# Modulation rows by DMA from a DRAM scratch, low weight parts in PSUM, and a new order of steps in an adaLN block

## The chip, the cores and the metric

The kernel runs on the eight cores of one Trainium2 chip. Each core computes 4 of 32 batches and has all weights. The time is the device time of the slowest core in microseconds, as the median of three runs.

## What is computed

```python
mod = (silu(c) @ wmod).reshape(B, 6, 1, 256)
sa, ca, ga, sb, cb, gb = mod[:, 0], ..., mod[:, 5]
ga = (2 * (ga >= 0) - 1) * maximum(abs(ga), 0.25)          # gb likewise
h = layernorm(x) * (1 + ca) + sa
x = x + ga * attention(h)     # linear attention, 16 heads of 16; ends in a layernorm with gamma, beta
h = layernorm(x) * (1 + cb) + sb
x = x + gb * ffn(h)           # fp4(h) @ fp4(w_gate).T, fp4(h) @ fp4(w_up).T, silu(gate) * up,
                              # fp4(that) @ fp4(w_down).T
```

x is (32, 512, 256) in float32 and the hidden width is 704. `fp4` rounds blocks of 16 values to a grid of 8 magnitudes with a scale for each block; the weights are rounded on the chip, once for each core.

## The kernel before

Each batch of 512 rows is 4 tiles of 128. A step is written `name:batch:tile`, and one string for each engine in `ORDER` (lines 36 to 152) lists the steps in the order in which that engine runs them. An engine never goes past a waiting step; semaphores tie the engines together. The orders were written by a planner, so that the FFN of one batch runs beside the attention of the next.

The set-up has the weights made while batch 0 passes through attention: four pieces (`w_max`, `w_scale`, `w_invert`, `w_fit`, `w_size`, `w_step`, `w_grid`, `w_fill`) of VectorE, GpSimd and ScalarE work, then `w_turn`, in which TensorE transposes blocks of 128 x 128 into PSUM. Units 0 to 2 are the gate and up weights; ScalarE copies their high part to float32r (line 724) and VectorE subtracts it from PSUM for the low part (line 1006). `idle` (line 1287) is two products nobody reads.

The first products of a batch are `turn_h` (transpose, line 1393), `project_qk` (line 1410) with its pointwise steps on ScalarE, VectorE (line 1029) and GpSimd (line 598), `states`, `fold_v` (line 1449), `turn_r`, `attend` (VectorE line 1073) and `project_o` (lines 1473 to 1479). VectorE and ScalarE then finish the layernorms (`y_stats`, `y_gain`, `y_add`, `x1_stats`), and GpSimd modulates (`modulate`, line 606). The FFN is `turn_tail`, `gate_up` (line 1244), the FP4 steps `h_max` to `h_fill`, `turn_hidden`, `down` (line 1556) and `residual`.

Five rows per batch of 256 values must stand in all 128 partitions: ga times gamma and ga times beta (`g_bc`, used by `y_gain` and by GpSimd's `shift`, line 592), 1 + cb and sb (`ln_bc`, used by `modulate`), and gb (`residual`). They lie in `rows` as a high part in partitions 0 to 3 and a low part from partition 64. `spread_g` (lines 1377 and 726) and `spread_ln` (lines 1482 and 786) multiply them by a selecting matrix into PSUM, from where ScalarE copies them. The gb row travels with x1 in `x1g` and is copied again by `keep` and `keep_late`.

SP starts all loads at once and then x of each next batch (`shift:b:3`) and the stores (`residual`).

Of the kernel before, what the change touches and what calls it, by code (L numbers as in the profile page):

```python
# [5 lines left out]
F32 = mybir.dt.float32  # L6
# [40 lines left out]
        x1_stats:1:1 project_qk:2:1 h_fill:0:1.- project_qk:2:2 project_qk:2:3 x_fit:1:1 shift:2:0 shift:2:1 shift:2:2
        h_fit:0:2.- shift:2:3 h_fill:0:2.- x_fill:1:1 modulate:1:2 modulate:1:3 h_fit:0:3.- stats:3:0 h_fill:0:3.-
        x_fit:1:3 y_stats:2:0 h_fit:1:0.- x_fill:1:3 x1_stats:2:0 y_stats:2:1 modulate:2:0 h_fill:1:0.- modulate:2:1
        project_qk:3:0 h_fit:1:1.- x1_stats:2:1 h_fill:1:1.- project_qk:3:1 modulate:2:2 project_qk:3:2 x_fit:2:1  # L50
        shift:3:0 project_qk:3:3 modulate:2:3 h_fit:1:2.- x_fill:2:1 shift:3:1 h_fill:1:2.- shift:3:2 shift:3:3
# [7 lines left out]
        spread_r:0:0 turn_r:0:0 w_turn:0:0 w_size:0:3 spread_ln:0:0 stats_join:1:0 y_join:0:0 norm:1:0 norm:1:1
        norm:1:2 norm:1:3 y_join:0:1 turn_h:1:0 w_turn:0:1 x1_join:0:0 modulate:0:0 project_qk:1:0 x1_join:0:1  # L60
        w_turn:0:2 project_qk:1:1 project_qk:1:2 project_qk:1:3 spread_g:1:0 w_turn:0:3 modulate:0:1 modulate:0:2
        x_size:0:0 spread_r:1:0 fold_v:1:0 turn_r:1:0 x_size:0:1 turn_tail:-:0.0 keep:0:0 modulate:0:3 gate_up:0:0.0
        w_turn:0:4 x_size:0:2 turn_tail:-:0.1 stats_join:2:0 y_join:1:0 gate_up:0:0.1 norm:2:0 norm:2:1 norm:2:2
        spread_ln:1:0 norm:2:3 h_size:0:0.- x1_join:1:0 y_join:1:1 gate_up:0:1.0 turn_h:2:0 x_size:0:3 modulate:1:0
        gate_up:0:1.1 project_qk:2:0 w_turn:0:5 x1_join:1:1 modulate:1:1 turn_hidden:0:0 project_qk:2:1 keep_late:0:0
        turn_tail:0.0:0.2 project_qk:2:2 h_size:0:1.- project_qk:2:3 gate_up:0:2.0 gate_up:0:2.1 turn_hidden:0:1
        spread_g:2:0 turn_tail:0.1:0.3 x_size:1:1 modulate:1:2 modulate:1:3 fold_v:2:0 spread_r:2:0 gate_up:0:3.0
        h_size:0:2.- gate_up:0:3.1 turn_r:2:0 turn_hidden:0:2 turn_tail:0.2:1.0 gate_up:1:0.0 keep:1:0 h_size:0:3.-
        stats_join:3:0 gate_up:1:0.1 norm:3:0 spread_ln:2:0 norm:3:1 norm:3:2 y_join:2:0 x_size:1:3 norm:3:3
        turn_hidden:0:3 turn_h:3:0 turn_tail:0.3:1.1 h_size:1:0.- x1_join:2:0 y_join:2:1 modulate:2:0 gate_up:1:1.0  # L70
        project_qk:3:0 gate_up:1:1.1 modulate:2:1 project_qk:3:1 x1_join:2:1 project_qk:3:2 turn_hidden:1:0
        h_size:1:1.- turn_tail:1.0:1.2 project_qk:3:3 modulate:2:2 gate_up:1:2.0 turn_hidden:1:1 spread_g:3:0
# [1540 lines left out]
```

## Time and profile before

| | |
|---|---|
| median of 3 runs | 248.93 us (248.85 to 249.74) |
| profiled run | 249.2 us |
| its span, slowest core | 247.5 us (others 244.8 to 246.8) |
| busy on that core | TensorE 231.6, weight loads 202.8, VectorE 200.2, GpSimd 156.6, ScalarE 134.9 us |
| DMA | 10.4 MB, 16 engines busy 12.5% on the main queue |

The views used are the spans of the cores, busy time by window, the timelines of the engines, the groups by line and the DMA issues. "Busy" on TensorE counts the latency of its pipelined products; the distance from one start to the next is what a product costs in a full queue.

### The profile page before, as it was taken

The page shows a single profiled execution, that of the slowest core. Times are in us where ns is not written, and L with a number is a line of the kernel's source. Part 1 is how long each engine was busy: PE and PEld are TensorE (multiplying, and loading weights), DVE is VectorE, ACT ScalarE, POOL GpSimd, SP SyncE. Part 2 cuts the span into 40 slices and gives each one's busy share as a digit, 9 for nine tenths or more (in the row PEclk, how much of TensorE's full clock was granted, in tenths as well). Part 3 has the DMA queues.
Part 4 walks back from the last instruction along what each step waited for, and adds up shares of the span by engine and source line. Part 5 has one row for each costly group of instructions (what it writes and reads, how often), then busy time and mean ns, then how long its engine had stood idle before and what let it go on. Part 6 is the DMA issues. An engine that isn't in the chain of part 4 may idle for free.

```text
span 247.5 us, 5074 instructions; the slowest of 8 cores (244.8 to 247.5 us)
## 1 busy us (share of the span) xinstructions
PE 231.6 (94%) x1694; PEld 202.8 (82%) x1694; DVE 200.2 (81%) x453; ACT 134.9 (55%) x265; POOL 156.6 (63%) x181
## 2 busy tenths in 40 slices
PE   8759997999899999999999999999999899999984
PEld 8643777877679987999899989898999799889963
DVE  0278799999777998888879997987878997986861
ACT  2251753547767687665458895455445426326341
POOL 7333496758877477985875679683656757662350
PEclk9997999999979999999999999999999999999999
DMA  6996000200002000002000002000000200002002
GB/s 153 301 330 252 0 3 13 76 1 1 3 0 87 1 0 3 0 3 87 0 3 0 1 0 89 3 0 1 3 0 1 84 4 0 0 0 87 3 0 89
DMA packets 3491, 10.40 MB, mean 42 GB/s; under 512 B 644, under 2 KB 900, under 8 KB 3208
## 3 DMA queue, kind: packets, MB, share of 16 engines
q1 hardware_dynamic: 3464, 10.06, 12.5%
q8 instruction: 14, 0.23, 0.4%
q14 instruction: 13, 0.11, 0.1%
...
## 4 chain that ended last, share of the span: by engine, by line
PE 58%; issue 9%; DVE 8%; POOL 5%; ACT 3%; POOLq 0%; DVEq 0%; ACTq 0%
PE bank L1244 21%; PE bank L1556 13%; PE bank L1410 7%; PE bank L1479 4%; PE bank L1543 2%; POOL hq L643 2%; PE bank L1449 2%; POOL hq_v L634 2%; PE bank L1476 2%; PE bank L1435 1%; PE bank L1506 1%; PE bank L1514 1%; PE bank L1413 1%; DVE gu_v L1000 1%; ACT xn L738 1%
## 5 line engine op out<-in xcount | busy, mean ns | idle before, releaser
L1244 PE MATMUL bank<-wgu_hi,tailT_hi 128*128 128x352 f32 x128 | 44.2, 345 | 0.2 <-DVE hh L1175 0.2
L1244 PE MATMUL bank<-wgu_lo,tailT_hi 128*128 128x352 f32 x128 | 41.2, 322 | 0.0
L1244 PE MATMUL bank<-wgu_hi,tailT_lo 128*128 128x352 f32 x128 | 41.2, 322 | 0.0
L643 POOL TENSOR_TENSOR hq<-hq_t,hq_ds 128x704 f32<-128x704 f32 (+1 forms) x17 | 22.6, 1330 | 28.1 <-DVE hq_t L1214 28.1
L1556 PE MATMUL bank<-wdn,hqT 128*128 128x256 f32 x128 | 30.3, 380 | 0.0
L634 POOL TENSOR_TENSOR hq_v<-hh,hq_r 128x704 f32<-128x704 f32 (+1 forms) x17 | 22.7, 1337 | 8.9 <-DVE hq_r L1200 8.9
L843 ACT ACTIVATE sg<-bank 128x352 f32<-128x352 f32 x32 | 14.7, 461 | 23.4 <-PE bank L1244 23.3
L1556 PEld LDWEIGHTS bank<-wdn,hqT 128*128 128x128 f32 x128 | 23.9, 190 | 3.0
L1244 PEld LDWEIGHTS bank<-wgu_hi,tailT_hi 128*128 128x128 f32 x128 | 24.0, 188 | 2.0 <-issue 1.0
L1175 DVE TENSOR_TENSOR hh<-sg,bank 128x352 f32<-128x352 f32 x32 | 16.5, 515 | 10.7 <-ACT sg L843 6.7
L1244 PEld LDWEIGHTS bank<-wgu_lo,tailT_hi 128*128 128x128 f32 x128 | 24.1, 188 | 0.4
L1244 PEld LDWEIGHTS bank<-wgu_hi,tailT_lo 128*128 128x128 f32 x128 | 24.0, 188 | 0.0
L1556 PE MATMUL bank<-wdn,tailH 128*128 128x256 f32 x64 | 16.8, 384 | 1.2 <-DVE y_out L1225 1.2
L1479 PE MATMUL bank<-wo,oT_f 128*128 128x256 f32 x64 | 17.2, 392 | 0.0
L519 POOL TENSOR_TENSOR rstd<-ve,half_neg 128x2 f32<-128x2 f32 (+1 forms) x12 | 11.8, 984 | 8.2 <-ACT ve L660 8.1
L1207 DVE SCALAR_TENSOR_TENSOR hq_t<-hq_a,hq_v 128x704 f32<-128x704 f32 (+1 forms) x17 | 14.6, 862 | 2.9 <-ACT hq_a L850 2.8
L850 ACT ACTIVATE hq_a<-hq_v 128x704 f32<-128x704 f32 (+1 forms) x17 | 12.9, 757 | 6.8 <-POOL hq_v L634 6.7
L625 POOL TENSOR_TENSOR xq<-xq_g,xq_ds 128x512 f32<-128x512 f32 (+1 forms) x10 | 9.9, 994 | 8.5 <-DVE xq_g L1158 4.6
L856 ACT ACTIVATE hqT<-bank 128x512 f32<-128x512 f32 x16 | 9.5, 595 | 10.5 <-PE bank L1543 10.4
L1214 DVE SCALAR_TENSOR_TENSOR hq_t<-hq_a,hq_t 128x704 f32<-128x704 f32 (+1 forms) x17 | 15.0, 890 | 0.2
L1183 DVE TENSOR_REDUCE hq_m<-hh 128x44 f32<-128x704 f32 (+1 forms) x17 | 14.2, 837 | 0.4
L831 ACT ACTIVATE tailH<-bank 128x256 f32<-128x256 f32 x16 | 6.1, 382 | 14.5 <-PE bank L1514 12.3
...
## 6 DMA issues: line engine op xcount, KB each, us to landing
x_in<-in_x SPq DMA_DIRECT2D x4, 512.0 KB, 3.6
...
gu_x<-in_gate_up_raw SPq DMA_DIRECT2D x2, 512.0 KB, 10.9
...
m_first<-in_mod_first SPq DMA_DIRECT2D x1, 512.0 KB, 4.7
```

The lines of the kernel that those rows point to most:

```text
L634: pool.tensor_tensor(blocks(hq_v[:, t % 2, c]), blocks(hh[:, t % 2, c]), spread(hq_r[:, t % 2, g]), ALU.mult).then_inc(S["hq_v_ready"], 1)
L643: pool.tensor_tensor(blocks(hq[:, t % 2, c]), blocks(hq_g[:, c]), spread(hq_ds[:, t % 2, g]), ALU.mult).then_inc(S["hq_ready"], 1)
L843: act.activation(sg[:, h], g_bank[:, 0:HALF], ACT.Silu).then_inc(S["sg_ready"], 1)
L850: act.activation(hq_a[:, c], hq_v[:, t % 2, c], ACT.Abs, scale=ROUND_K).then_inc(S["hq_a_ready"], 1)
L1175: dve.tensor_tensor(hh[:, t % 2, h * HALF:(h + 1) * HALF], sg[:, h], u_bank[:, 0:HALF], ALU.mult).then_inc(S["hh_ready"], 1)
L1183: dve.tensor_reduce(out=hq_m[:, g], in_=blocks(hh[:, t % 2, c]), axis=AX.X, op=ALU.max, apply_absolute_value=True).then_inc(S["hq_m_ready" ...
L1207: dve.scalar_tensor_tensor(hq_t[:, c], hq_a[:, c], ROUND_MIN, hq_v[:, t % 2, c], ALU.max, ALU.subtract).then_inc(S["hq_t_ready"], 1)
L1214: dve.scalar_tensor_tensor(hq_g[:, c], hq_a[:, c], ROUND_MIN, hq_t[:, c], ALU.max, ALU.subtract).then_inc(S["hq_g_ready"], 1)
L1244: last = pe.matmul(out_, a, w, start=n == 0, stop=n == len(pairs) - 1)
L1410: pe.matmul(qk_banks[t][:], a, w, start=n == 0, stop=False)
L1479: last = pe.matmul(y, oT_f[:, n, tile], wo[:, n], start=False, stop=n == KC - 1)
L1556: last = pe.matmul(d_bank[:, 0:D], a, wdn[:, j], start=j == DH, stop=j == DH - 1)
```

## The change

The rows that are spread are now written to `values` (4 partitions), stored once in a DRAM scratch, and read back by SP into all partitions: `spread_g` and `spread_ln` become steps of SP, and their parts on TensorE and ScalarE go. `g_bc`, `ln_bc` and `gb_bc` get memory of their own, `x1`, `x1k` and `x1l` lose the gb row, and `split_rows` treats only the row of `project_o`, 256 columns in place of 1536.

In units 0 to 2 the transposes open an accumulation, and a new step `w_low` adds to it the product of minus the identity with the high part, so that PSUM holds the low part; ScalarE copies it out. VectorE's part of `w_turn` goes. A new step `idle_late` (two idle products, five times) is added. All five orders are written anew.

```diff
-        shift:0:3 shift:1:3 shift:2:3 residual:0:3 residual:0:1 residual:1:3 residual:1:1 residual:2:3 residual:2:1
-        residual:3:2 residual:3:1 residual:3:3""",
+        set_rows spread_ln:0:0 spread_g:0:0 shift:0:3 spread_g:1:0 shift:1:3 spread_ln:1:0 spread_g:2:0 shift:2:3
+        residual:0:1 spread_g:3:0 spread_ln:2:0 residual:0:3 spread_ln:3:0 residual:1:1 residual:1:3 residual:2:1
+        residual:2:3 residual:3:2 residual:3:1 residual:3:3""",
...
-        stats:0:0 w_fit:0:0 w_fill:0:0 set_rows project_qk:0:0 w_fit:0:1 project_qk:0:1 w_fit:0:2 project_qk:0:2
-        project_qk:0:3 shift:0:0 shift:0:1 shift:0:2 shift:0:3 w_fit:0:3 w_fill:0:1 stats:1:0 y_stats:0:0 w_fill:0:2
...
+        stats:0:0 w_fit:0:0 w_fill:0:0 set_rows project_qk:0:0 w_fit:0:1 project_qk:0:1 shift:0:0 project_qk:0:2
+        project_qk:0:3 shift:0:1 shift:0:2 shift:0:3 w_fit:0:2 w_fit:0:3 stats:1:0 w_fill:0:1 y_stats:0:0 w_fill:0:2
...
-        fold_v:0:0 invert_qk:0:0 w_step:0:2 fold_v_low:0:0 w_grid:0:1 w_invert:0:3 w_grid:0:2 w_turn:0:0 attend:0:0
-        attend:0:1 stats:1:0 stats_means:1:0 w_step:0:3 w_grid:0:3 y_stats:0:0 y_means:0:0 y_gain:0:0 y_stats:0:1
-        y_means:0:1 y_add:0:0 y_gain:0:1 x1_stats:0:0 turn_h:1:0 x1_means:0:0 y_add:0:1 x1_stats:0:1 w_turn:0:1
...
+        w_step:0:1 w_invert:0:3 fold_v_low:0:0 fold_v:0:0 w_grid:0:1 stats:1:0 attend:0:0 attend:0:1 stats_means:1:0
+        w_step:0:2 w_grid:0:2 w_step:0:3 y_stats:0:0 y_means:0:0 y_gain:0:0 y_stats:0:1 y_means:0:1 y_add:0:0
+        turn_h:1:0 w_grid:0:3 y_gain:0:1 y_add:0:1 project_qk:1:0 x1_stats:0:0 x1_means:0:0 project_qk:1:1
...
-        project_qk:0:3 idle:0:1 idle:0:2 set_v idle:0:3 set_bv states:0:0 spread_g:0:0 idle:0:4 fold_v:0:0 w_turn:0:0
-        idle:0:5 idle:0:6 turn_r:0:0 idle:0:7 attend:0:0 attend:0:1 idle:0:8 idle:0:9 project_o:0:0 project_o:0:1
-        spread_ln:0:0 project_o:0:2 project_o:0:3 turn_h:1:0 idle:0:10 idle:0:11 w_turn:0:1 w_turn:0:2 project_qk:1:0
-        project_qk:1:1 project_qk:1:2 project_qk:1:3 w_turn:0:3 spread_g:1:0 states:1:0 w_turn:0:4 fold_v:1:0
...
+        set_c set_qk turn_h:0:0 set_qk_row set_rows set_v project_qk:0:0 project_qk:0:1 project_qk:0:2 set_bv
+        project_qk:0:3 idle:0:0 idle:0:1 idle:0:2 idle:0:3 states:0:0 w_turn:0:0 fold_v:0:0 idle:0:4 idle:0:5
+        turn_r:0:0 idle:0:6 attend:0:0 attend:0:1 w_low:0:0 idle:0:7 project_o:0:0 project_o:0:1 project_o:0:2
+        project_o:0:3 turn_h:1:0 idle:0:8 idle:0:9 idle:0:10 idle:0:11 w_turn:0:1 project_qk:1:0 w_low:0:1 w_turn:0:2
+        project_qk:1:1 project_qk:1:2 project_qk:1:3 idle_late:0:0 w_turn:0:3 w_low:0:2 idle_late:0:1 states:1:0
+        idle_late:0:2 idle_late:0:3 w_turn:0:4 fold_v:1:0 turn_r:1:0 idle_late:0:4 turn_tail:-:0.0 attend:1:0
+        attend:1:1 gate_up:0:0.0 project_o:1:0 project_o:1:1 gate_up:0:0.1 turn_tail:-:0.1 project_o:1:2 project_o:1:3
...
-        turn_hidden:2:3 down:2:3.1 gate_up:3:1.0 gate_up:3:1.1 down:2:3.0 turn_tail:3.0:3.2 turn_hidden:3:0 down:3:0.1
-        gate_up:3:2.0 gate_up:3:2.1 turn_tail:3.1:3.3 down:3:0.0 gate_up:3:3.0 turn_hidden:3:1 gate_up:3:3.1
...
+        gate_up:3:1.0 gate_up:3:1.1 down:2:3.0 turn_tail:3.0:3.2 gate_up:3:2.0 gate_up:3:2.1 turn_hidden:3:0
+        down:3:0.1 turn_hidden:3:1 turn_tail:3.1:3.3 down:3:0.0 gate_up:3:3.0 gate_up:3:3.1 down:3:1.1 down:3:1.0
...
+            def set_rows(*_):
+
+                sp.wait_ge(U["g_rows_ready"], 2)
+                sp.wait_ge(U["cb_row_ready"], 1)
+                sp.wait_ge(U["sb_row_ready"], 1)
+                sp.wait_ge(U["gb_row_ready"], 1)
+                sp.dma_start(values_kept[:], values[:]).then_inc(U["values_stored"], 16)
+                sp.wait_ge(U["values_stored"], 16)
+
+            def spread_g(b, _):
+
+                reached(sp, "u_ready", b, T, T - 1, T)
+                reached(sp, "xb_ready", b, T, T - 1, T)
+                sp.dma_start(g_bc[:], values_kept[b:b + 1, V_G:V_G + 2 * D].broadcast_to([P, 2 * D])).then_inc(S["g_bc_loaded"], 16)
+
+            def spread_ln(b, _):
+
+                reached(sp, "h2_ready", b, T, T - 1, T)
+                sp.dma_start(ln_bc[:], values_kept[b:b + 1, V_LN:V_LN + 2 * D].broadcast_to([P, 2 * D])).then_inc(S["ln_bc_loaded"], 16)
+                reached(sp, "f_o_ready", b, T, T - 1, 2 * T)
+                sp.dma_start(gb_bc[:, b % 2], values_kept[b:b + 1, V_GB:].broadcast_to([P, D])).then_inc(S["gb_bc_loaded"], 16)
...
-                reached(pool, "g_bc_ready", b, 1, 0)
+                pool.wait_ge(S["g_bc_loaded"], 16 * (b + 1))
...
+            def w_low(_, unit):
+
+                for n, (src, parts) in enumerate(turned(unit)):
+                    act.wait_ge(U["w_low_mm"], turned_before(unit) + n + 1)
+                    act.activation(parts[1], src, ACT.Copy).then_inc(U["w_lo_ready"], 1)
...
-            def w_turn(_, unit):
-
-                for n, (src, (hi, lo)) in enumerate(turned(unit)):
-                    dve.wait_ge(U["w_hi_ready"], turned_before(unit) + n + 1)
-                    dve.tensor_tensor(lo, src, hi.bitcast(F32), ALU.subtract).then_inc(U["w_lo_ready"], 1)
...
+            def idle_late(*_):
+
+                pe.wait_ge(U["w_lo_ready"], turned_before(2))
+                for n in range(2):
+                    pe.matmul(bank[6][:, KC * P:(KC + 1) * P], ident[:], ident[:], start=True, stop=True)
...
+            def w_low(_, unit):
+
+                pe.wait_ge(U["minus_ready"], 1)
+                for n, (dst, parts) in enumerate(turned(unit)):
+                    pe.wait_ge(U["w_hi_ready"], turned_before(unit) + n + 1)
+                    pe.matmul(dst, minus_ident[:], parts[0], start=False, stop=True,
+                              skip_group_check=True).then_inc(U["w_low_mm"], 1)
...
-                reached(pe, "ln_bc_ready", b, 1, 0, 1)
-                reached(pe, "gb_ready", b, 1, 0, 1)
+                reached(pe, "o_ready", b, KC, KC - 1, KC)
```

## Rows read from the trace of the kernel before

**Rows 1.** The cores: us from first to last instruction, mean granted TensorE clock.
```profile
core 1: 247.5 us, clock 0.986
```

**Rows 2.** Core 1 by stage: length, then busy us (instructions) of each engine, clock, DMA.
```profile
28.00:60.00 32.00, 28.86 (x313) 24.58 (x314) 31.18 (x65) 17.50 (x31) 24.35 (x20) 1.00 0.06 18
60.00:76.65 16.65, 15.24 (x147) 12.58 (x146) 12.69 (x32) 11.18 (x24) 13.16 (x22) 0.90 0.00 1
76.65:213.00 136.35, 135.31 (x944) 122.94 (x943) 119.61 (x280) 82.88 (x167) 93.92 (x105) 1.00 0.05 17
213.00:247.50 34.50, 29.73 (x169) 26.31 (x167) 22.43 (x46) 13.65 (x27) 13.91 (x12) 1.00 0.09 32
```

**Rows 3.** Core 1, timeline of TensorE: start, us, instruction, [idle before and what ended it].
```profile
67.84 0.76 PE L1424 MATMUL bank<-f_qk 128*32 128x32 f32 x64 [0.83 <-DVE f_qk L1029]
...
70.00 1.93 PE L1449 MATMUL bank<-s_f,wvT 128*128 128x128 f32 x8
...
76.65 0.32 PE L1244 MATMUL bank<-wgu_hi,tailT_hi 128*128 128x352 f32 x1
...
212.89 0.38 PE L1506 MATMUL bank<-ident,hq 128*128 128x128 f32 x2
```

**Rows 4.** Core 7, timeline of TensorE at the same three places.
```profile
68.03 1.16 PE L1449 MATMUL bank<-s_f,wvT 128*128 128x128 f32 x8
...
74.08 0.32 PE L1244 MATMUL bank<-wgu_hi,tailT_hi 128*128 128x352 f32 x1
...
210.34 0.38 PE L1506 MATMUL bank<-ident,hq 128*128 128x128 f32 x2
```

**Rows 5.** Core 1 in one window of 1 us.
```profile
71.00:72.00 1.00, 1.00 (x7) 1.00 (x6) 0.53 (x3) 0.52 (x2) 1.00 (x3) 0.50 0.00 0
```

**Rows 6.** Core 1, timeline of VectorE from 32 to 60 us.
```profile
32.74 1.75 DVE L967 TENSOR_TENSOR rows<-rows_f,rows 4x1536 fp32r<-4x1536 f32 x1
...
46.85 1.39 DVE L1073 SCALAR_TENSOR_TENSOR oT_f<-bank,bvs,rT 128x512 f32<-128x512 f32 x2
48.17 1.39 DVE L885 BATCH_NORM_STATS2 stat<-x_in 128x6 f32<-128x256 f32 x4
...
51.60 1.62 DVE L1000 SCALAR_TENSOR_TENSOR dn_v<-dn_a,dn_x 128x1408 f32<-128x1408 f32 x1
...
58.17 1.39 DVE L1012 SCALAR_TENSOR_TENSOR hT_lo<-bank,caT,hT_hi 128x512 fp32r<-128x512 f32 x2
```

**Rows 7.** Core 1, groups of instructions by line and shape: busy us, mean ns.
```profile
L1006 DVE TENSOR_TENSOR wgu_lo<-bank,wgu_hi 128x512 fp32r<-128x512 f32 x4 | 2.5, 673 | 0.0
```

**Rows 8.** Core 1, timeline of TensorE: idle steps, and spreads of batch 1.
```profile
56.82 1.06 PE L1291 MATMUL bank<-ident 128*128 128x128 f32 x8
...
83.56 0.40 PE L1485 MATMUL bank<-rows,sel 128*128 128x512 f32 x1
83.80 0.28 PE L1486 MATMUL bank<-rows,sel 128*128 128x256 f32 x1
83.92 0.28 PE L1473 MATMUL bank<-rows,sel 128*128 128x256 f32 x1
```

**Rows 9.** Core 1, DMA issues: count, KB each, median us from issue to landing.
```profile
x_in<-in_x SPq DMA_DIRECT2D x4, 512.0 KB, 3.6
...
m_first<-in_mod_first SPq DMA_DIRECT2D x1, 512.0 KB, 4.7
...
out<-y_out SPq DMA_DIRECT2D x2, 128.0 KB, 2.2
```

**Rows 10.** Core 1, timeline of GpSimd from 27 to 42 us.
```profile
27.41 1.40 POOL L557 TENSOR_TENSOR rows_f<-gates,v_rows 4x256 f32<-4x256 f32 x2 [4.66 <-DVE gates L947]
...
35.88 2.50 POOL L598 TENSOR_TENSOR qk_prod<-f_qk 128x256 f32<-128x256 f32 x2
38.90 2.86 POOL L592 TENSOR_TENSOR xb<-x_in,g_bc 128x256 f32<-128x256 f32 x4 [0.52 <-ACT g_bc L732]
```

**Rows 11.** Core 1, timeline of GpSimd at its end.
```profile
238.60 1.75 POOL L643 TENSOR_TENSOR hq<-hq_t,hq_ds 128x352 f32<-128x352 f32 x2 [1.60 <-DVE hq_t L1214]
```

More of the change, by code:

```diff
@@ L47 @@
[L47 to L51, printed above, removed]
@@ L55 @@
+        modulate:3:0 modulate:3:1 h_fit:2:1.- x_fit:3:1 h_fill:2:1.- x1_stats:3:1 h_fit:2:2.- h_fill:2:2.- x_fill:3:1
+        modulate:3:2 modulate:3:3 h_fit:2:3.- h_fill:2:3.- x_fit:3:3 h_fit:3:0.- x_fill:3:3 h_fill:3:0.- h_fit:3:1.-
         h_fill:3:1.- h_fit:3:2.- h_fill:3:2.- h_fit:3:3.0 h_fit:3:3.1 h_fill:3:3.0 h_fill:3:3.1""",
     "scalar": """
-        set_c stats_join:0:0 norm:0:0 norm:0:1 norm:0:2 norm:0:3 set_qk w_size:0:0 turn_h:0:0 set_rows project_qk:0:0
-        project_qk:0:1 split_rows project_qk:0:2 project_qk:0:3 w_size:0:1 w_size:0:2 set_v spread_g:0:0 fold_v:0:0
@@ L59 @@
[L59 to L72, printed above, removed]
-        gate_up:1:2.1 turn_tail:1.1:1.3 modulate:2:3 x_size:2:1 fold_v:3:0 h_size:1:2.- gate_up:1:3.0 spread_r:3:0
@@ new lines @@
+        set_c stats_join:0:0 norm:0:0 norm:0:1 norm:0:2 set_qk norm:0:3 w_size:0:0 turn_h:0:0 set_rows project_qk:0:0
+        set_v project_qk:0:1 split_rows project_qk:0:2 project_qk:0:3 w_size:0:1 spread_r:0:0 fold_v:0:0 turn_r:0:0
+        w_turn:0:0 w_size:0:2 stats_join:1:0 w_size:0:3 norm:1:0 w_low:0:0 norm:1:1 norm:1:2 norm:1:3 y_join:0:0
+        turn_h:1:0 y_join:0:1 w_turn:0:1 project_qk:1:0 w_turn:0:2 x1_join:0:0 project_qk:1:1 w_low:0:1 modulate:0:0
+        project_qk:1:2 project_qk:1:3 w_turn:0:3 x1_join:0:1 modulate:0:1 w_low:0:2 x_size:0:0 spread_r:1:0 fold_v:1:0
@@ new lines @@
+        turn_r:1:0 keep:0:0 turn_tail:-:0.0 modulate:0:2 modulate:0:3 gate_up:0:0.0 x_size:0:1 stats_join:2:0
+        gate_up:0:0.1 y_join:1:0 norm:2:0 norm:2:1 norm:2:2 w_turn:0:4 turn_tail:-:0.1 x_size:0:2 norm:2:3 x_size:0:3
+        x1_join:1:0 turn_h:2:0 h_size:0:0.- modulate:1:0 gate_up:0:1.0 y_join:1:1 w_turn:0:5 modulate:1:1
+        gate_up:0:1.1 project_qk:2:0 turn_hidden:0:0 project_qk:2:1 turn_tail:0.0:0.2 project_qk:2:2 gate_up:0:2.0
+        h_size:0:1.- project_qk:2:3 x1_join:1:1 gate_up:0:2.1 keep_late:0:0 turn_hidden:0:1 turn_tail:0.1:0.3
@@ new lines @@
+        modulate:1:2 fold_v:2:0 h_size:0:2.- gate_up:0:3.0 spread_r:2:0 x_size:1:1 gate_up:0:3.1 turn_r:2:0
+        turn_hidden:0:2 turn_tail:0.2:1.0 modulate:1:3 gate_up:1:0.0 stats_join:3:0 h_size:0:3.- keep:1:0
+        gate_up:1:0.1 x_size:1:3 norm:3:0 y_join:2:0 norm:3:1 norm:3:2 norm:3:3 turn_hidden:0:3 x1_join:2:0
+        turn_tail:0.3:1.1 turn_h:3:0 y_join:2:1 h_size:1:0.- gate_up:1:1.0 project_qk:3:0 gate_up:1:1.1 modulate:2:0
+        project_qk:3:1 x1_join:2:1 turn_hidden:1:0 modulate:2:1 h_size:1:1.- turn_tail:1.0:1.2 project_qk:3:2
@@ L198, in adaln_block @@
         rows = sb("rows", [P, R_END], F32R)
+        values = sb("values", [NB, V_END])
+        g_bc = sb("g_bc", [P, 2 * D])
+        ln_bc = sb("ln_bc", [P, 2 * D])
+        gb_bc = sb("gb_bc", [P, 2, D])
         caT = sb("caT", [P, KC, NB])
@@ L497, in store @@
                 sp.dma_start(out_v[b][:, tiles], y_out[:, tiles]).then_inc(S[f"stored_{t // 2}"], 16)
-            run("sync", dict(shift=load_next, residual=store))
+            run("sync", dict(shift=load_next, residual=store, set_rows=set_rows, spread_g=spread_g, spread_ln=spread_ln))
             for pair in range(2):
```

239 lines of the change are left out of this document (109 added, 130 removed).

## The prediction

> **What bounds the kernel now.** The view of the cores comes first. The slowest, core 1, spans 247.5 us at a mean granted clock of 0.986 [rows 1]. The profiled run took 249.2 us, so 1.7 us lie around the span, and it is 0.3 us above the median of 248.93. My sum is made against 249.2.
>
> Busy time by stage cuts core 1 into three [rows 2]. From 76.65 us, where the first gate product starts, to 213 us, TensorE is busy 135.31 of 136.35 us; VectorE has 119.61, ScalarE 82.88, GpSimd 93.92. TensorE is the bound there: its columns are the time. From 28 to 60 us it is VectorE, 31.18 of 32 us against 28.86 on TensorE (idle steps included). From 213 us on no engine is full; the chain runs tile by tile through the FP4 steps.
>
> Core 7 confirms the middle stage. Its first gate product is at 74.08 us and its transposition in the tail at 210.34, 136.26 us later; on core 1 it is 76.65 and 212.89, 136.24 us later [rows 3, 4]. So a set-up that ends earlier ends the kernel earlier by as much, as long as the middle stays bound by TensorE.
>
> The same rows price the clock. Core 1 starts `fold_v:1:0` at 70.00 us and the gate product 6.65 us later; core 7 needs 6.05 us. Core 1's clock was granted at 0.50 in 71 to 72 us [rows 5], the lower level of 1.2 GHz, after TensorE had waited 0.83 us ahead of 67.84 us [rows 3]. That fall costs 0.60 us.
>
> **Part 1, the spreads leave TensorE.** Each batch loses `spread_g` (512 columns) and `spread_ln` (512 and 256). In the middle stage starts at 83.56, 83.80 and 83.92 us give 0.24 us for 512 columns and 0.12 for 256 [rows 8]. There lie `spread_g` of batches 2 and 3 and `spread_ln` of batches 1, 2 and 3: 2 x 0.24 + 3 x 0.36 = 1.56 us. The rest of the middle is the same products in another order, so -1.5 us, if no wait opens. Bounds: 0, where the wait for another engine takes the time (TensorE has 1.04 us of idle time in that stage), and -2.5 us if that idle time goes too. ScalarE loses twelve copies; it is 61% busy in the middle, and I cost them at nothing.
>
> **Part 2, the spreads come by DMA.** Each batch now has three loads of 256, 256 and 128 KB from a scratch. For batches 1 to 3 SP issues them behind steps that end long before use, and the load of x or a store behind them has microseconds to spare; cost 0. The cover is that distance. Without it a `modulate` on GpSimd waits a whole load, 3.6 us by the 512 KB load of x [rows 9], with the FP4 fits queued behind it.
>
> Batch 0 has no such cover. The rows of gamma and beta are ready at 27.41 + 1.40 = 28.8 us [rows 10]. A small store lands 2.2 us after its issue and x's load 3.6 [rows 9]. With some 0.9 us for issuing three loads, of which g comes last, g_bc is there at about 35.5 us (28.8 + 2.2 + 0.9 + 3.6); today's first addition with it starts at 38.90 [rows 10]. The far bound is the 4.7 us of a load in the crowded start [rows 9] for both: 39.1 us.
>
> The Trainium skill (DMA: Bandwidth & Descriptors, Anatomy of one DMA) fits 2.0 us plus bytes over 436 GB/s for one DMA, most of it the receipt from the target memory, heaviest in HBM; that would put g_bc at about 35.2 us as an estimate, and it speaks against a round trip through DRAM that used to be one product and one copy.
>
> Waiting for g_bc stands GpSimd at `shift:0:0`, now ahead of `project_qk:0:2`, whose head products VectorE awaits. Those products end today at 35.88 + 2.50 = 38.4 us [rows 10]; with g_bc at 35.5 they still do, and three more additions of 0.72 us follow: 40.5 us, against 38.90 + 2.86 = 41.8 today. SP can then load batch 1's x, landing at 40.5 + 0.3 + 3.6 = 44.4 us. `stats:1:0` now stands ahead of `attend:0:0` on VectorE, so attention waits for this load. After the statistics (1.39 us) and two attends (1.39) this ends at 47.2 us, against 46.85 + 1.39 = 48.24 [rows 6]. It is a new wait, and every microsecond that g_bc is late passes through it.
>
> **Part 3, the low parts move from VectorE to TensorE.** VectorE loses six subtractions, four of 673 ns [rows 7] and two shorter, 3.7 us; and `split_rows` shrinks from 1536 to 256 columns, from 1.75 us [rows 6] to some 0.4. In all 5.0 us leave the full engine. TensorE gains six products, 4 x 0.24 + 2 x 0.18 = 1.3 us, and five `idle_late` steps of about 0.5 us (1.06 us for two with the latency of the last [rows 8]); they stand where it waits. ScalarE gains six copies that it has room for (17.50 of 32 us busy [rows 2]).
>
> VectorE runs full from 48.24 us to `turn_h:1:0` at 58.17 [rows 6], 9.9 us. In the new order statistics (1.4), `w_grid:0:3` (1.62 [rows 6]), `y_gain:0:1` and `x1_stats:0:0` (four operations on 256 columns like those of the statistics, about 1.5) leave this stretch, while `w_step:0:2` and `w_grid:0:2` (about 1.8) come in: 7.1 us, so 54.3 us. TensorE's way (project_o without the 0.36 us of `spread_ln`, transposition, first copy) gives some 54.8. The later counts: 3.35 us gained. From there to the gate product TensorE also does `w_turn:0:2` (six transposes, some 0.7 us) and one low product pair (0.47): 2.2 us are left. The idle steps plug the gaps where the clock fell on core 1; I take its 0.6 us as gained. Set-up: -2.8 us.
>
> Bounds: all 5.0 us off VectorE plus the clock, -5.6; and with both DMAs at 4.7 us, 3.6 us late, +0.8.
>
> **Part 4, the tail.** The same steps with some changed places. `gate_up:3:2.0` moves ahead of `turn_hidden:3:0` and `down:3:0.1`, which helps; residual steps stand between FP4 steps, which hurts. The last fill waited 1.60 us for VectorE [rows 11]; that is the most to gain, and two residual operations, about 0.85 us, the most I see lost. I take 0.
>
> **Sum.** 249.2 - 1.5 - 2.8 + 0 = 244.9 us.
>
> **The rivals.** (a) The set-up gain doesn't reach the gate product: another step (the FP4 path of x, ScalarE with its low-part copies in one queue with `norm` and `project_qk`) is late next. For it speaks that VectorE is busy only 12.69 of 16.65 us from 60 to 76.65 us [rows 2], so relief there may be worth little; against it, its waits hang on products that now come earlier. Half of 2.2 us and the clock's 0.6 are lost: 249.2 - 1.5 - 1.1 = 246.6 us. (b) The middle stage is no longer bound by TensorE alone. VectorE has 88% of it, and the order puts its work elsewhere; from 5 us of new waits on, all is gone. At 4 us of waits: 248.9 us, no change. (c) Slower: g_bc of batch 0. The mechanism is the store and load in series, the place is GpSimd's `shift:0:0` and behind it the load of x and `stats:1:0`. With 35.5 us the kernel gains 4.3; each later microsecond costs one, so it turns slower from 39.8 us on. Spread loads read one DRAM row 128 times, of which no row here has a price; at 42 us for g_bc, 6.5 us late, it ends at 244.9 + 6.5 = 251.4 us. Against it: all loads of the start have landed by then, so the queue is free. (d) The change doesn't do what it says: the idle steps leave the clock falling. The new order has TensorE wait for `f_qk` of tile 3 from about 35 to 37 us, longer than the 0.83 us that went before the fall on core 1 [rows 3]. One more fall and the old one: 244.9 + 0.6 + 0.6 = 246.1 us.
>
> **How the numbers follow.** Forecast (243.9 to 245.7) 0.40; better than that, by the bounds of the set-up, 0.10; (a) 0.17; (d) 0.08; (b) 0.12; (c) 0.13. The range must reach over (a), (d), the deep end of the set-up and most of (b): 242.4 to 248.9. A measurement here can tell about 0.5%, 1.2 us, from no change. Faster by more: forecast, better, (a), (d) minus a little, 0.72. Within: most of (b), a little of (c), 0.14. Slower: 0.14.
>
> **What would show it.** Right: the first gate product near 73.9 us on the slowest core; 134.7 us from there to the tail's transposition in place of 136.24; GpSimd's first addition with g_bc at 35 to 36 us; no low clock near 70 us. Wrong: a long wait of GpSimd on the g_bc load or of VectorE on x; GpSimd waiting on ln_bc in batches 1 to 3; idle time of TensorE above 1 us in the middle. What would break the sum most is a middle stage longer than 135 us.

## The result, and the profile after

The changed kernel takes 250.29 us (median of 15 runs, 249.31 to 251.49) beside 249.18 us for the kernel before; the ratio is 1.0053, 95% interval 1.0035 to 1.0071. It is slower by half a per cent, 1.3 us by that ratio and 1.1 us by the medians, where the forecast was 244.9 us and the range ended at 248.9. The profiled run took 251.16 us. In this and in the runs below some executions are left out in which one die ran at a granted clock near 0.88; where few others remain, I use the mean span of all cores whose clock averaged above 0.95, called the mean core. The groups ran on different chips, and only their own kernel before tells what a chip does: its mean core took 246.2, 246.1, 246.5 and 245.7 us in the four groups. For the 15 runs of the changed kernel that figure of before isn't on record, so a difference of a few tenths between its mean core and another kernel's says nothing.

The cores first (span, mean clock), which answer to [rows 1]:

```profile
core 0: 246.6 us, clock 0.979
core 1: 249.4 us, clock 0.973
core 2: 245.7 us, clock 0.984
core 3: 245.0 us, clock 0.993
core 4: 247.4 us, clock 0.986
core 5: 245.1 us, clock 0.993
core 6: 246.1 us, clock 0.979
core 7: 248.1 us, clock 0.979
```

The slowest spans 249.4 us against 247.5. The spread is new: over the 15 runs the mean core takes 246.2 us, just as long as before (246.2 us over the 23 runs of before in the first experiments), but the standard deviation of a core is 1.7 us against 0.7. A core that kept a clock of 1.00 throughout took 243.1 us on average (four of 120) against 245.6 before; at 0.979 it took 247.2 against 246.9. The kernel's time is that of its slowest core.

Core 1 by stage (length, busy us of PE, PEld, DVE, ACT, POOL, clock, DMA share, GB/s), cut where its own stages end, as in [rows 2]:

```profile
28.00:60.00 32.00, 28.30 (x272) 24.61 (x273) 25.34 (x56) 15.15 (x27) 22.15 (x18) 0.95 0.15 39
60.00:78.97 18.97, 18.53 (x185) 15.75 (x184) 14.35 (x34) 14.15 (x30) 15.64 (x22) 1.00 0.13 35
78.97:214.00 135.03, 133.78 (x937) 122.13 (x936) 121.68 (x283) 81.46 (x161) 94.10 (x107) 1.00 0.09 29
214.00:249.40 35.40, 29.90 (x168) 26.11 (x166) 23.65 (x46) 12.57 (x26) 14.47 (x12) 1.00 0.07 24
```

From 28 to 60 us VectorE is busy 25.34 us, where it had 31.18: the stage has lost its bound and yet ends later. The places of [rows 3] on TensorE of core 1:

```profile
44.28 1.09 PE L1448 MATMUL bank<-ident,xn 128*128 128x128 f32 x8 [3.02 <-ACT xn L781]
...
45.81 0.77 PE L1251 MATMUL bank<-hT_hi,wvs_hi 128*128 128x512 f32 x1
...
47.23 0.63 PE L1251 MATMUL bank<-hT_hi,wvs_hi 128*128 128x512 f32 x1
...
48.51 0.51 PE L1251 MATMUL bank<-hT_hi,wvs_hi 128*128 128x512 f32 x1
...
78.97 0.32 PE L1251 MATMUL bank<-wgu_hi,tailT_hi 128*128 128x352 f32 x1
...
213.80 0.41 PE L1515 MATMUL bank<-ident,hq 128*128 128x128 f32 x2
...
221.75 0.41 PE L1515 MATMUL bank<-ident,hq 128*128 128x128 f32 x2
...
223.63 0.40 PE L1251 MATMUL bank<-wgu_hi,tailT_hi 128*128 128x352 f32 x1 [1.26 <-ACT tailT_hi L847]
...
229.39 0.38 PE L1515 MATMUL bank<-ident,hq 128*128 128x128 f32 x2
```

The first gate product starts at 78.97 us, 2.32 us later than before and 5.1 us later than forecast. From there to the transposition in the tail it takes 134.83 us against 136.24; from that to the end of the span (249.4) 35.6 us against 34.6. So +2.3, -1.4 and +1.0 make the 1.9 us by which the span grew.

Where the set-up lost its time is read backwards from the wait of 3.02 us ahead of 44.28 us. Timeline of core 1, all engines (SPq is SyncE's queue, with the five transfers; the start, the duration, the instruction, and the idle time ahead with what ended it):

```profile
28.43 1.86 POOL L582 TENSOR_TENSOR values<-gates,v_rows 4x256 f32<-4x256 f32 x2 [1.78 <-DVE gates L959]
...
30.32 0.27 SPq L491 DMA_DIRECT2D values_kept<-values  x1
...
32.24 0.33 SPq L503 DMA_DIRECT2D ln_bc<-values_kept  x1
...
32.61 0.43 SPq L505 DMA_DIRECT2D gb_bc<-values_kept  x1
...
33.08 0.43 SPq L498 DMA_DIRECT2D g_bc<-values_kept  x1
...
39.04 0.73 POOL L617 TENSOR_TENSOR xb<-x_in,g_bc 128x256 f32<-128x256 f32 x1 [3.86 <-DMA g_bc<-values_kept]
...
39.72 1.41 POOL L623 TENSOR_TENSOR qk_prod<-f_qk 128x256 f32<-128x256 f32 x2
...
41.23 0.69 DVE L1026 TENSOR_REDUCE qks<-qk_prod 128x32 f32<-128x512 f32 x1 [2.65 <-POOL qk_prod L623]
...
42.59 0.55 DVE L1047 RECIPROCAL qks_r<-qks_e 128x64 f32<-128x64 f32 x1
...
43.17 1.06 ACT L781 ACTIVATE xn<-qks_r 128x1024 f32<-128x1024 f32 x1 [6.42 <-DVE qks_r L1047]
43.26 0.33 SPq L483 DMA_DIRECT2D x_in<-in_x  x1
```

The chain is: values ready at 30.3, stored by 32.2, three loads issued, g_bc last at 33.08, landed and used at 39.04 after GpSimd had waited 3.86 us. Behind that addition in GpSimd's order stand the last two head products (39.72), on them VectorE's sum of heads (it waited 2.65 us), the reciprocal, ScalarE's `spread_r` (43.17) and TensorE's `turn_r` (44.28). The DMA issues of the same stretch (KB, us to landing):

```profile
ln_bc<-values_kept SPq DMA_DIRECT2D x1, 256.0 KB, 4.1
g_bc<-values_kept SPq DMA_DIRECT2D x1, 256.0 KB, 5.8
gb_bc<-values_kept SPq DMA_DIRECT2D x1, 128.0 KB, 4.3
```

What the clock did after TensorE's wait, core 1 (PE busy first, the clock last but two):

```profile
42.00:44.00 2.00, 0.00 (x0) 0.00 (x0) 1.97 (x3) 0.82 (x1) 2.00 (x3) 1.00 0.00 0
...
46.00:48.00 2.00, 2.00 (x6) 1.60 (x6) 2.00 (x5) 1.85 (x4) 2.00 (x1) 0.50 0.00 0
48.00:50.00 2.00, 2.00 (x8) 1.57 (x7) 0.77 (x2) 0.00 (x0) 1.16 (x1) 0.81 0.00 0
68.00:72.00 4.00, 4.00 (x87) 3.62 (x86) 3.48 (x9) 3.32 (x10) 3.74 (x6) 1.00 0.02 4
```

It fell to 0.50, the level of 1.2 GHz; in the timeline above three attend products take 1.42 us from 45.81 on. The same fall stands on seven of the eight cores between 40 and 50 us. On core 2 it doesn't, after a wait of 1.98 us for `turn_r` (the other seven waited 2.01 to 3.02 us), and there the stretch from g_bc's first use to the gate product is 38.49 us:

```profile
36.76 0.73 POOL L617 TENSOR_TENSOR xb<-x_in,g_bc 128x256 f32<-128x256 f32 x1 [2.80 <-DMA g_bc<-values_kept]
```
```profile
75.25 0.32 PE L1251 MATMUL bank<-wgu_hi,tailT_hi 128*128 128x352 f32 x1
```

On core 1 it is 39.93, on the other six 39.95 to 40.01. Over these seven cores g_bc comes into use anywhere from 34.59 to 39.04 us, and the gate product always follows at the same distance: within this kernel every microsecond that g_bc is late costs one.

That the values are late on core 1 goes with its first 20 us: its clock is low longest there, from 8 to 18 us, and its store is issued at 30.32 us. The two cores without such an early fall issue it at 26.68 and 26.86 us, the others at 27.70 to 29.16. Near 70 us, where core 1 had its fall before [rows 5], the clock is 1.00 on all cores.

### The profile page after: what moved, and what is told of

The parts are those of the page before. It is cut to its first block and busy times, and to the rows that moved or that the text cites. A ratio compares the mean times of both kernels' runs of the same rounds, so it can differ in the third digit from the quotient of the medians.

```text
span 249.4 us, 5100 instructions; the slowest of 8 cores (245.0 to 249.4 us)
## 1 busy us (share of the span) xinstructions
PE 234.7 (94%) x1708; PEld 207.2 (83%) x1708; DVE 198.4 (80%) x447; ACT 132.1 (53%) x261; POOL 156.3 (63%) x182
## 5 line engine op out<-in xcount | busy, mean ns | idle before, releaser
L1251 PE MATMUL bank<-wgu_lo,tailT_hi 128*128 128x352 f32 x128 | 41.2, 322 | 0.0
L1251 PE MATMUL bank<-wgu_hi,tailT_lo 128*128 128x352 f32 x128 | 41.2, 322 | 0.0
L668 POOL TENSOR_TENSOR hq<-hq_t,hq_ds 128x704 f32<-128x704 f32 (+1 forms) x17 | 23.0, 1353 | 27.7 <-DVE hq_t L1220 27.7
L1565 PE MATMUL bank<-wdn,hqT 128*128 128x256 f32 x128 | 30.3, 380 | 0.0
L1213 DVE SCALAR_TENSOR_TENSOR hq_t<-hq_a,hq_v 128x704 f32<-128x704 f32 (+1 forms) x17 | 15.2, 893 | 3.9 <-ACT hq_a L862 3.8
L1220 DVE SCALAR_TENSOR_TENSOR hq_t<-hq_a,hq_t 128x704 f32<-128x704 f32 (+1 forms) x17 | 16.0, 941 | 0.2
L775 ACT ACTIVATE e_qk<-bank,neg_one 128x512 f32<-128x512 f32 x16 | 11.0, 690 | 8.0 <-PE bank L1427 7.8
L543 POOL TENSOR_TENSOR rstd<-ve,half_neg 128x2 f32<-128x2 f32 (+1 forms) x12 | 10.0, 830 | 7.1 <-ACT ve L685 7.0
```

What stands on the lines that cost most here:

```text
L668: pool.tensor_tensor(blocks(hq[:, t % 2, c]), blocks(hq_g[:, c]), spread(hq_ds[:, t % 2, g]), ALU.mult).then_inc(S["hq_ready"], 1)
L775: act.activation(e_qk[:, t % 2], qk_banks[t][:], ACT.Exp, bias=neg_one[:]).then_inc(S["e_ready"], 1)
L1213: dve.scalar_tensor_tensor(hq_t[:, c], hq_a[:, c], ROUND_MIN, hq_v[:, t % 2, c], ALU.max, ALU.subtract).then_inc(S["hq_t_ready"], 1)
L1220: dve.scalar_tensor_tensor(hq_g[:, c], hq_a[:, c], ROUND_MIN, hq_t[:, c], ALU.max, ALU.subtract).then_inc(S["hq_g_ready"], 1)
L1251: last = pe.matmul(out_, a, w, start=n == 0, stop=n == len(pairs) - 1)
L1565: last = pe.matmul(d_bank[:, 0:D], a, wdn[:, j], start=j == DH, stop=j == DH - 1)
```

## Experiments

Sixteen runs follow, of thirteen kernels, in four groups, each group on one chip beside the kernel before. All are the changed kernel with the edit shown, unless said.

**1. g_bc of batch 0 first**, and ln_bc and gb_bc behind the load of x.
```diff
-        set_rows spread_ln:0:0 spread_g:0:0 shift:0:3 spread_g:1:0 ...
+        set_rows spread_g:0:0 shift:0:3 spread_ln:0:0 spread_g:1:0 ...
```


> The changed kernel, with the load of g_bc of batch 0 first and the two loads of ln_bc and gb_bc behind the load of x. In the changed kernel g_bc of batch 0 took 5.8 us to land behind ln_bc and gb_bc, in batches 1 to 3 alone it took 3.2 to 3.3 us, and it is issued about 0.8 us later than it could be. Theory A (the late g_bc delays all that follows on the critical path): it lands near 35.7 us, GpSimd's wait of 3.86 us falls to about 0.6, the first gate product comes 2 to 3 us earlier, and the time is 247.3 to 248.3 us. Rival (the set-up is held by something else, the order on DVE or TensorE for one): the wait shrinks just so, but the gate product stays within 0.5 us and the time within 0.5 us of the changed kernel.


Measured: 247.5 us (three runs, 247.05 to 247.62), ratio 0.9938, interval 0.9904 to 0.9972; the mean core 243.6 us, 2.6 below the changed kernel. GpSimd of core 3, the slowest in the profile, and the DMA issues of core 0:

```profile
35.95 0.73 POOL L616 TENSOR_TENSOR xb<-x_in,g_bc 128x256 f32<-128x256 f32 x1 [1.81 <-DMA g_bc<-values_kept]
```
```profile
g_bc<-values_kept SPq DMA_DIRECT2D x1, 256.0 KB, 3.6
ln_bc<-values_kept SPq DMA_DIRECT2D x1, 256.0 KB, 5.1
gb_bc<-values_kept SPq DMA_DIRECT2D x1, 128.0 KB, 5.0
```

Alone, g_bc lands in 3.6 us on that core and in 3.3 to 4.6 on the eight. The wait of GpSimd is 0.8 us on the mean of the cores in place of 3.3, TensorE waits 1.0 us at most for `turn_r`, the clock stays at 1.00 from 18 us on, on all cores, and the gate product comes at 73.4 us on their mean, against 76.2 with the change and 75.2 before. Theory A holds.

But the gain of the set-up is 1.8 us on that mean, not the 2.8 of the forecast, and on the slowest core the gate product comes at 75.51 us. With g_bc out of the way the load of x is the next to be waited for. VectorE and the load on core 3:

```profile
44.80 1.40 DVE L896 BATCH_NORM_STATS2 stat<-x_in 128x6 f32<-128x256 f32 x4 [1.15 <-DMA x_in<-in_x]
```
```profile
x_in<-in_x SPq DMA_DIRECT2D x1, 512.0 KB, 4.6
```

Four cores wait so, 0.84 to 1.19 us; their load takes 4.3 to 4.6 us and from g_bc's use to the gate product it is 39.2 to 39.8 us. On three of the others (loads of 3.3 to 3.4 us) it is 38.5; on core 1, where GpSimd never waits for g_bc, 39.4. In the changed kernel no core waits for x (loads of 3.1 to 3.5 us). This edit puts two loads right behind x; whether they slow it wasn't tried, and on four cores they don't.

**2. The store made twice, so all loads of batch 0 start later.**
```diff
                 sp.wait_ge(U["values_stored"], 16)
+                sp.dma_start(values_kept[:], values[:]).then_inc(U["values_stored"], 16)
+                sp.wait_ge(U["values_stored"], 32)
```


> The changed kernel, with the store of the values to DRAM made twice, the second one waited for too, so that all three loads of batch 0 start about 1.9 us later. Theory A: one for one, the time is 1.5 to 2.3 us above the changed kernel's, near 252.2 us. Rival (the set-up is held by something else): under 0.5 us.


Measured: ratio 1.0136 (1.0085 to 1.0187), the mean core 248.3 us, 2.1 above the changed kernel, for a second store of 1.9 us. That is the size that theory A asks for. The profiled run alone shows less: g_bc comes into use at 37.2 us on the mean of the cores against 36.5, and the gate product at 77.4 against 76.2. The load of g_bc took 3.3 to 4.4 us there, in the same third place but issued 1.3 to 2.0 us behind the first of the three in place of 0.8.

**3. The last orders as before, 4. without the late idle steps.**
```diff
-        turn_tail:3.0:3.2 gate_up:3:2.0 gate_up:3:2.1 turn_hidden:3:0 down:3:0.1 turn_hidden:3:1 turn_tail:3.1:3.3
+        turn_tail:3.0:3.2 turn_hidden:3:0 down:3:0.1 gate_up:3:2.0 gate_up:3:2.1 turn_tail:3.1:3.3
...
```


> The changed kernel, with the last part of the orders of VectorE (from h_max:3:0 on), TensorE (from down:2:2.0 on) and ScalarE (from turn_tail:2.3:3.1 on) as before. Theory B (the last stage, 35.6 us against 34.6 before, is longer by its new order): the stretch from the last but two transposition to the end falls to 34.6 us, the time by 0.8 to 1.1 us. Rival (the stretch is longer by the core's clock or chance): within 0.3 us of the changed kernel.

> The changed kernel without its five late idle steps. If they hold the clock, as the two traces suggest, the fall to 0.50 near 70 us comes back on most cores and the stretch from the first product of fold_v:1 to the first gate product grows from 5.6 to 6.1 to 6.6 us, the time by 0.3 to 0.6 us. Rival (they stand in TensorE's way): the time falls by up to 0.5 us.


With the old last orders the ratio was 1.0049 (1.0024 to 1.0075), not told apart from the changed kernel's. The stretch itself did as theory B said. TensorE of core 1 of that kernel:

```profile
215.91 0.41 PE L1515 MATMUL bank<-ident,hq 128*128 128x128 f32 x2
...
217.50 1.10 PE L1565 MATMUL bank<-wdn,tailH 128*128 128x256 f32 x4 [0.53 <-DVE y_out L1232]
...
222.33 0.41 PE L1515 MATMUL bank<-ident,hq 128*128 128x128 f32 x2
```

From the first of these rows to the last it is 6.42 us (215.91 to 222.33), where the changed kernel takes 7.64 (221.75 to 229.39) and waits 1.26 us for `tailT_hi` in between. From the tail's first transposition (213.80 us on core 1 of the changed kernel) to the end of the span it is 34.6 to 34.9 us on every core against 35.5 to 35.8 with the change and 34.4 to 34.6 before (some expectations put this stretch 0.2 us shorter). The total didn't show 0.9 us, and neither did the mean core, 246.2 us in both kernels and each uncertain by 0.2: the set-ups, which scatter by 1.8 us, can have taken it back in these runs. Run 9 shows it in the mean core. Without the late idle steps the ratio was 1.0108 (1.0058 to 1.0158) on three runs, the mean core 246.8 us, but no clock fell near 70 us, on any core, and from the first product of `fold_v:1` to the gate product it took 5.7 us where the changed kernel has 5.6. That expectation missed, so I took it up again below.

**5. Four more idle steps where TensorE waits for g_bc.**
```diff
-        idle:0:4 idle:0:5 turn_r:0:0
+        idle:0:4 idle:0:5 idle:0:12 idle:0:12 idle:0:12 idle:0:12 turn_r:0:0
```


> The changed kernel with four more idle steps on TensorE ahead of turn_r of batch 0 (2.1 us by the 1.06 us of two such steps), where it waits 2.0 to 3.0 us for the late g_bc. g_bc stays as late as it is. On seven of eight cores of the changed kernel the clock is 0.50 for some 3 us behind that wait, and from the first use of g_bc to the first gate product they take 39.9 to 40.0 us against 38.5 on the core without the fall. Theory A1 (1.4 us of the loss are the clock's answer to the wait): the fall goes, that stretch is 38.5 us on most cores, the time 248.7 to 249.3 us. Rival A2 (only the lateness costs, the low clock lies beside other waits): the fall goes and the time stays within 0.4 us of the changed kernel's 250.3.


Measured: 248.5 us, ratio 0.9948 (0.9904 to 0.9991), the mean core 245.0 us. g_bc is as late as ever (36.3 us on the mean), and no core has the fall. Core 7, the latest, waits 4.12 us for g_bc and then needs 38.52 us; all eight need 38.50 to 38.54:

```profile
37.85 0.74 POOL L617 TENSOR_TENSOR xb<-x_in,g_bc 128x256 f32<-128x256 f32 x1 [4.12 <-DMA g_bc<-values_kept]
```
```profile
38.75 2.84 PE L1298 MATMUL bank<-ident 128*128 128x128 f32 x24
43.12 1.09 PE L1448 MATMUL bank<-ident,xn 128*128 128x128 f32 x8 [1.53 <-ACT xn L781]
...
76.37 0.32 PE L1251 MATMUL bank<-wgu_hi,tailT_hi 128*128 128x352 f32 x1
```

A1 holds: 1.4 us of the loss were the clock's answer to the wait, not the wait. The cores still differ by 1.3 us in standard deviation, against 1.7 with the fall.

**6 to 8. A longer warm-up, in three kernels.**
```diff
-                warm_up(WARM_UP // 2)
+                warm_up(WARM_UP)
```


> The changed kernel with the second warm-up of TensorE (at 8 us, ahead of the products with qk_w) twice as long, 12 products in place of 6, 3.2 us, so that TensorE doesn't wait for the load of qk_w. At 8 to 18 us most cores of both kernels show a clock of 0.50, some don't. Theory C (the changed kernel passes on when a core's set-up ends, so that the slowest of eight counts for more: its cores lie 1.7 us apart in standard deviation, those of before 0.7): without the early fall the cores draw together and the slowest comes 1 to 2.5 us earlier, 248 to 249.3 us. Rival (the cores' spread comes from their loads and not from the clock): under 0.5 us.

> The kernel before with the same longer warm-up. Theory C (VectorE, busy 31.2 of the 32 us from 28 to 60, takes up what TensorE gains earlier): within 0.5 us of before, 248.4 to 249.3. Rival (before passes the early clock on as the changed kernel does): 1 to 2 us faster.

> The changed kernel with g_bc of batch 0 loaded first and the longer warm-up. By theory A and C together all cores come near the two undisturbed ones of the kernel with g_bc first alone (spans 242.2 us each at a clock of 1.00), the time is 244.3 to 246 us. Rival (the slowest core is slow by its loads): 247 us or more, as with g_bc first alone.


The changed kernel with it: 248.2 us (three runs), ratio 0.9955 (0.9897 to 1.0014), the mean core 0.8 us faster, its deviation 1.3 us in place of 1.7. The kernel before with it: ratio 0.9975 (0.9918 to 1.0032), the mean core 0.1 us faster. Theory C fits in direction for both: before, what TensorE's clock did in the first 20 us hardly came through; with the change it does. It isn't shown apart from the fall of run 5, for in the profile of the changed kernel with the longer warm-up only three cores have the fall behind the wait for g_bc, in place of seven, and 1.4 us on four cores fewer is 0.7 us on the mean of eight. The warm-up doesn't do away with the early fall (the three other cores with a fall had it there), and together with g_bc first, where TensorE hardly waits, it gave nothing: one run, 249.08 us, and a mean core of 243.4 us against 243.6. The 244.3 to 246 us expected of it were missed.

**9. Both repairs.** The edits of 1 and 3 together.


> The changed kernel with g_bc of batch 0 first and the last part of the orders of VectorE, TensorE and ScalarE as before. In the traces the stretch behind the last but two transposition was 34.3 us before, 35.4 with the change, 34.5 with the change and the old last orders, on every core; the total of that kernel could not show it, since its cores' set-ups lie further apart than that. Theory B: 0.9 us below the kernel with g_bc first alone, 246.2 to 246.8 us. Rival (0.9 us of that stretch is given back elsewhere): 247.4 us as without.


Measured: 246.6 us, ratio 0.9869 (0.9834 to 0.9905). The tail is 34.6 to 34.9 us on every core, the mean core takes 242.8 us. It beats both kernels. Against run 1, and with before at 246.5 here and 246.2 there, the old last orders are worth 1.0 us in the mean core. Its fastest core and its slowest:

```profile
core 0: 240.5 us, clock 1.000
core 1: 244.9 us, clock 0.979
```

**10. The late idle steps again.**


> The changed kernel with the four more idle steps ahead of turn_r of batch 0 and without the five late ones. Without the late ones alone the clock near 70 us stayed at 1.00 on all eight cores. Theory D (the late steps do nothing for the clock): no fall at 66 to 74 us, time within 0.4 us of the 248.4 us with both. Rival D2 (the late steps prevent the fall that before shows on two cores in eight): falls on some cores, up to 0.6 us slower.


Measured: ratio 1.0044 (1.0013 to 1.0075), against 0.9948 with them, on another chip: the time expected of theory D was missed by 2 us. The profiles don't bear out a difference of 2 us: from g_bc's use to the gate product it is 38.4 us without them and 38.5 with, no low clock in either. See 13.

**11. Low parts back on VectorE, with g_bc first.**
```diff
+            def w_turn(_, unit):
+                for n, (src, (hi, lo)) in enumerate(turned(unit)):
+                    dve.wait_ge(U["w_hi_ready"], turned_before(unit) + n + 1)
+                    dve.tensor_tensor(lo, src, hi.bitcast(F32), ALU.subtract).then_inc(U["w_lo_ready"], 1)
```


> The changed kernel with g_bc of batch 0 first and the low parts of the gate and up weights made by VectorE as before, six operations of 673 ns, 4.0 us; everything else stays. Theory E (VectorE still bounds the set-up once g_bc is early, so the low parts' move is worth most of its 4.0 us): the first gate product 2 to 4 us later than with g_bc first alone, 73.4 us on the mean core, and the time 249.4 to 251.4 us. Rival (TensorE's and ScalarE's chain bounds it, VectorE has the room): under 0.7 us.


One run, 249.89 us; the mean core 246.4 us, 2.8 above the kernel of 1, of which before shows 0.2 as the chips' own. On the four cores of the profile whose clock averaged above 0.95 the stretch behind g_bc was 40.4 to 43.2 us where it had been 38.5 to 39.8. Theory E holds: the move is worth 2 to 3 us. Part of that is again the clock's: the two cores at 42.7 and 43.2 us have a fall to 0.50 near 50 us, the two at 40.4 and 41.2 have none.

**12. The orders of before, with the new mechanisms.** All orders of before without their spread and low-part steps; the new ones stand where the changed kernel has them, g_bc first.


> The spreads by DMA, with g_bc of batch 0 first, and the low parts by TensorE, but in the orders of before on all engines, with the new steps put in where the changed kernel has them and no late idle steps. Theory F (the mechanisms make the gain, the new orders add little): the middle 135.1 us, the last stretch 34.4 us, the first gate product within 0.7 us of the 73.4 us that the mean core has with g_bc first alone, and 246 to 247.3 us. Rival (the gain needs the new orders): the first gate product stays near the 75.2 us of before and the time is 247.5 us or more.


Theory F fell: ratio 1.0173 (1.0135 to 1.0211). GpSimd never waits for g_bc there, and still the gate product comes at 77.8 us on the mean of the cores and the middle is 1.9 us longer than before. GpSimd of its core 0:

```profile
35.09 1.64 POOL L623 TENSOR_TENSOR qk_prod<-f_qk 128x256 f32<-128x256 f32 x1 [0.86 <-DVE f_qk L1035]
36.70 2.80 POOL L617 TENSOR_TENSOR xb<-x_in,g_bc 128x256 f32<-128x256 f32 x4
43.37 3.18 POOL L589 TENSOR_TENSOR dn_v<-dn_x,w_r 128x1408 f32<-128x1408 f32 x1 [3.87 <-DVE w_r L999]
```

The additions start without a wait, 3.87 us of idle time open further back. Only the tail, 34.5 us on the mean, is as before. Four of the eight cores also have a fall to 0.50 between 54 and 63 us, but the four without it are late too (76.7 to 77.6 us). So the mechanisms gain nothing in the old orders; where my insertion of the new steps was unlucky and where the order as such fails stays open.

**13 to 16. One chip for the late idle steps and the best kernel.**


> The changed kernel with four more idle steps ahead of turn_r of batch 0 once more, on one chip with the same without the late steps: 0.9948 of before as measured on another chip, if that was no chip's doing; theory D2 (the late steps gain 2 us) needs this one 1.5 to 2.5 us below the other, theory D (chips differ by how late the loads of batch 0 land) has the two within 0.4 us of each other.

> The same without the five late idle steps. From g_bc's first use to the first gate product the two profiles had 38.5 us with the late steps and 38.4 without, and no low clock near 70 us in either. Theory D: within 0.4 us of the one with them. Theory D2: 1.5 to 2.5 us above it, 1.004 of before as on the other chip.

> The kernel with g_bc of batch 0 first and the old last orders once more, on the chip of the others of this group, for the comparison with the one without late idle steps: 246 to 247 us, 0.985 to 0.990 of before.

> The changed kernel with g_bc of batch 0 first, the last orders as before, and without the five late idle steps. With g_bc early TensorE is busy 8.00 of the 8 us from 60 to 68, the late steps among that with 2.2 us. Theory G (TensorE now bounds the set-up, so its idle steps cost what they take): no new clock fall, the first gate product 1 to 2 us earlier and the time 244.5 to 246 us. Rival G2 (VectorE's chain stands right behind): within 0.4 us of the kernel with the late steps. Rival G3: without them the clock falls near 70 us and the time rises by 0.3 to 0.6 us.


Here only mean cores can be compared (before 245.7 us). With and without the late steps: 245.1 and 245.3 us, each uncertain by 0.3. With both repairs 242.2 us, and 242.4 without the late steps. Theory D holds, D2 and G fall: the five late steps neither cost nor gain more than a few tenths, with g_bc late or early. The stage says it more sharply than the total: from g_bc's use to the gate product the cores of runs 5 and 13, wherever the clock is above 0.95, take 38.48 to 38.54 us with the steps, those of 10 and 14 take 38.40 to 38.46 without. That TensorE is busy 8.00 of 8 us from 60 to 68 us with them was no sign that its idle steps bound it. Of the 1.2 us between the mean cores of 5 and 10 before shows 0.4 as the chips' own; the rest is open, as are the 0.7 us of run 4. The best kernel is 3.5 us below before on the mean core here and 3.6 on the other chip, its two fastest runs 244.74 and 245.16 us.

## Why the prediction failed, step by step

**Part 1 was right.** 134.83 us from the gate product to the tail's transposition, forecast 134.7; rival (b) didn't occur. It is 134.8 to 135.2 us in all kernels with the new orders, on every core whose clock averaged above 0.95.

**Part 2 held the failing step.** It read the wait of GpSimd at `shift:0:0` right and named who stands behind it, the head products that VectorE awaits, but priced them at nothing, because with g_bc at 35.5 us they would end at 38.4 as before. Two terms of that were mis-sized. First, the load: 3.6 us by x's load, measured 5.8 on core 1 (4.8 to 5.8 on the cores) behind two others; 3.3 to 4.6 with g_bc first. (Run 2, with the same place and more distance, had 3.3 to 4.4, so the place alone doesn't set it.) The values were also ready at 30.3 and not 28.8 us. The store was right (1.9 us against 2.2). g_bc came into use at 39.04 us, just inside the far bound of 39.1. Second, the slack: rival (c) had the mechanism and the slope (the seven cores above, and the size of run 2), but its turning point of 39.8 us was a sum over gains that included the tail at nothing and no answer of the clock. 3.5 us late, the forecast of 244.9 becomes 248.4; the fall behind TensorE's 3.02 us of waiting adds 1.4, the tail 1.0: 250.8, against 251.16 profiled. By the same figures the turning point lay near 37.4 us, an estimate. The prediction's own far bound says the same: g_bc at 39.1 us was to make the set-up 0.8 us longer, with g_bc at 39.04 it was 2.3, and the fall is 1.4 of the difference. Rival (d) had the fall, but at another place and at 0.6 us.

**The path to attention was the wrong one of two.** I followed the load of x to `stats:1:0` ahead of `attend:0:0`. What ended last was the other branch, head products, sum, reciprocal, `spread_r`, `turn_r`; VectorE came to the statistics of x at 46.62 us without a wait. With g_bc first the path that I had followed becomes the live one on four cores (run 1), at up to 1.2 us, which the forecast didn't have either.

The Trainium skill (DMA: Bandwidth & Descriptors, Rules for kernel authors) says that two transfers to two halves of the partitions gain nothing, since both are spread over the same 16 engines. No run here splits a load so; three whole loads in one queue do show a price of standing behind others, 4.8 to 5.8 us for the third, issued 0.8 us behind the first, against 3.3 to 4.6 alone. By the fit under Anatomy of one DMA, a section of the same page of the Trainium skill that is on transfers issued from GpSimd, such a load takes 2.6 us, an estimate; issued from SyncE it took 3.3 to 4.6 us alone here, and the measurement decides.

**Part 3 had the direction right and the size too large.** VectorE's relief is there: with g_bc first it is busy 27.7 to 29.4 of the 32 us from 28 to 60 us, where core 1 had 31.18, and run 11 prices the move of the low parts at 2 to 3 us. (The 25.34 us of the changed kernel say less, as VectorE also waits for GpSimd there.) But with g_bc in use at 35.95 us on the slowest core of run 1, near the 35.5 of the forecast, the gate product came at 75.51 us and not near 73.9: 1.1 us gained against core 1 of before, and 1.8 on the mean of the cores, where the forecast was 2.8. That the forecast's own stretch, 35.5 to 73.9 us, is 38.4 us long and run 5 measured 38.5 is partly luck: it was worked out along VectorE, with g_bc in time, and run 5 has it where g_bc is late and ends the wait. What failed first was that the set-up no longer waited for VectorE but for GpSimd. The clock near 70 us did stay up, but not because of `idle_late`: without those steps it did too.

**Part 4 was wrong.** I took 0 and saw 0.85 us as the most to lose; it lost 1.0 us, 0.9 of which run 3 gives back. The move of `gate_up:3:2.0` ahead of `turn_hidden:3:0` and `down:3:0.1`, of which I wrote that it helps, took away, as I read it, the work that lay beside ScalarE's copy of the tail: TensorE now waits 1.26 us for `tailT_hi` at 223.63, and `turn_hidden:3:1` stands ahead of the next transposition on top. Which of the places put back does how much wasn't tried singly.

**What no step held** is that the time is the slowest of eight. Before, a longer warm-up gave the mean core 0.1 us (run 7), and the cores' spans differed by 0.7 us in standard deviation; I read that as VectorE's full stage evening out what the clocks did in the first 20 us. With the change the values are stored at 26.7 to 30.3 us, roughly by how long the core's clock was low, and what follows keeps that distance. That the lost stage is the reason is argued and not shown.
